# Attention over 16 heads on one core: value matmuls of four heads in four column quarters, normalization and output projection per group of heads

### What is the reference?

```python
x = x + _L0_attn_ref(_layernorm(x), ...)          # 8 blocks of linear attention and feed-forward
x = x + _L0_xattn_ref(ctx_1024, _layernorm(x))    # dynamic time warping
x = x + _L0_ffn_ref(_layernorm(x), ...)           # experts that choose their tokens
x = x + _L1_attn_ref(_layernorm(x), ...)          # the stage that the change touches
x = x + _L1_xattn_ref(_layernorm(x), ctx_1024, ctx_1024, ...)
x = x + _L1_ffn_ref(_layernorm(x), ...)

def _L1_attn_ref(query, Wq, bq, Wk, bk, Wv, bv, Wo, bo, conv_w, conv_b):
    B, S, E, H, KS = (2, 256, 128, 16, 3)
    DH = E // H
    b, s, e = query.shape                          # (2, 512, 128)
    Q = (query @ Wq.T + bq).reshape(b, s, h, dh).transpose(0, 2, 1, 3)
    K = ...                                        # K and V in the same way
    scores = jnp.einsum('bhqd,bhkd->bhqk', Q, K) / np.sqrt(dh).astype(np.float32)
    x = scores.transpose(0, 2, 1, 3).reshape(b * s, h, s)
    x = lax.conv_general_dilated(x, conv_w, window_strides=(1,), padding=[(KS // 2, KS // 2)], ...)
    x = x + conv_b[None, :, None]
    scores = x.reshape(b, s, h, s).transpose(0, 2, 1, 3)
    weights = jax.nn.softmax(scores, axis=-1)
    out = jnp.einsum('bhqk,bhkd->bqhd', weights, V).reshape(b, s, e)
    return out @ Wo.T + bo
```

### Which lines change?

The units stay the same, but are written out one after the other instead of in a loop, with constant indices.

- Value matmuls: those of four heads (a group) are issued together, one chunk of keys at a time for each of the four heads, and head h writes PSUM partitions 32h to 32h+31, which places its weights in column quarter h. A group is weighed in four pieces, laid between the score pairs of the first two units of the next group. Tiles vd and pT have six buffers each.
- Scores: three score pairs instead of two, and scores run two units ahead. The exponentials of a unit get their four biases from one pair of small VectorE operations.
- Taps: from the third unit on, VectorE has no part in them. ScalarE makes the first tap of even units and GpSimd of odd ones, and GpSimd adds both.
- Normalization and projection: for each group, TensorE spreads the reciprocal sums (four matmuls of 32 columns), VectorE multiplies, and four matmuls of 128 columns add the group's part of the projection to a PSUM bank that starts with the residual. The copies of the heads' outputs, their DMAs and the block behind the loop are gone.
- The semaphores of the first stage are cleared and freed behind it. The parameters get 512 columns more (a copy of Wo in another order), the constants 36.

The core of the diff; the removed lines of the attention stage stand in the listing above, and only the added ones are shown here.

```diff
-            sems[name] = ctx.enter_context(nc.semaphore(name))
+            sems[name] = nc.alloc_semaphore(name=name)
...
+            nc.clear_and_free_semaphores([h for n, h in sems.items() if n.startswith("l0")])
...
+        GROUP = 4
+        GROUPS = UNITS // GROUP
+        EACH = GROUPS // B
+        RING = 6
         Q32 = 32
         G4, NR = P // Q32, S // Q32
+        PIECE = NR // 4
...
+        vd = sb("vd", [P, RING, NR, G4 * DH])
+        kc = sb("kc", [P, 4, S])
+        kl, kz = sb("kl", [P, 2, S]), sb("kz", [P, 2, S])
+        prob = sb("prob", [P, 2, NC, S])
+        pT = sb("pT", [P, RING, NC, S])
...
+        sums, rsum = sb("sums", [P, 2, NC * GROUP]), sb("rsum", [P, 2, NC * GROUP])
+        rexp = sb("rexp", [P, NC, GROUP * G4 * DH])
+        norm, on = sb("norm", [P, P]), sb("on", [P, P])
+        wo = sb("wo", [P, G4, EACH * P])
...
+        psS = [g.psum[:, 2 * i:2 * i + 2] for i in range(3)]
+        psO, psX = g.ps[6], g.ps[7]
...
+                def scores(n, p):
+                    half = 2 * n + p
+                    if p == 0:
+                        if n < 2:
+                            pe.wait_ge(s.kcd, n + 1)
+                        else:
+                            pe.wait_ge(s.kc, n - 1)
+                    if half >= 3:
+                        pe.wait_ge(s.exp, 2 * (half - 2))
                     for c in range(2):
                         q0 = (2 * p + c) * P
+                        nc.tensor.matmul(psS[half % 3][:, c], QT[:, n // H, q0:q0 + P], kc[:, n % 4], start=True,
+                                         stop=True).then_inc(s.S, 1)
...
+                def weigh(m, piece):
+                    if piece == 0:
+                        pe.wait_ge(s.T, 2 * GROUP * (m + 1))
+                        pe.wait_ge(s.vd, GROUP * (m + 1))
+                        if m >= 1:
+                            pe.wait_ge(s.on, 2 * m)
+                        if m == 0:
+                            pe.wait_ge(s.V, 2 * NC)
+                    for r in range(piece * PIECE, (piece + 1) * PIECE):
+                        for h in range(GROUP):
+                            n = GROUP * m + h
+                            nc.tensor.matmul(psO[h * Q32:(h + 1) * Q32, 0:P], vd[:, n % RING, r],
+                                             pT[:, n % RING, :, r * Q32:(r + 1) * Q32], start=(r == 0),
+                                             stop=(r == NR - 1))
+                    if piece == 3:
+                        pe.wait_ge(s.rexp, G4 + m + 1)
+                        for c in range(NC):
+                            last = nc.tensor.matmul(psO[:, P + c * Q32:P + (c + 1) * Q32], rexp[:, c], g.C("same32"),
+                                                    start=True, stop=True)
+                        last.then_inc(s.O, 1)
+                def project(m):
+                    pe.wait_ge(s.on, 2 * m + 2)
+                    if m == EACH:
+                        pe.wait_ge(s.out, 1)
+                    e = m % EACH
+                    if e == 0:
+                        nc.tensor.matmul(psX, g.C("ident"), g.xT[:, m // EACH], start=True, stop=False)
+                    for q in range(G4):
+                        last = nc.tensor.matmul(psX.rearrange("p (c g j) -> p g c j", c=NC, g=G4)[:, q],
+                                                wo[:, q, e * P:(e + 1) * P], on[:],
+                                                start=False,
+                                                stop=(e == EACH - 1 and q == G4 - 1))
+                    last.then_inc(s.proj, 1)
...
+                for n in range(UNITS):
+                    m, at = n // GROUP - 1, n % GROUP
+                    for p in range(2):
+                        if n + 2 < UNITS:
+                            scores(n + 2, p)
+                        if n == 0:
+                            pe.wait_ge(s.V, p + 1)
+                            values(g.ps[6 + p], 0, 2 + p)
+                        if n in (1, 2):
+                            if n == 1 and p == 0:
+                                pe.wait_ge(s.nrep1, 1)
+                            pe.wait_ge(s.V, 2 * n + p + 1)
+                            values(g.ps[6 + p], 1, 2 * (n - 1) + p)
+                        if m >= 0 and at < 2:
+                            weigh(m, 2 * at + p)
+                        if m >= 0 and at == 2 and p == 0:
+                            project(m)
+                for piece in range(4):
+                    weigh(GROUPS - 1, piece)
+                project(GROUPS - 1)
...
+                def taps(n):
+                    b = n // H
+                    if n == H:
+                        act.wait_ge(s.QT, 2)
+                    nc.scalar.activation(kc[:, n % 4], KT[:, b, 1:S + 1], ACT.Identity, scale=tap(n, 1)
                                          ).then_inc(s.k1, 1)
+                    if n >= 4:
+                        act.wait_ge(s.kc, n - 3)
+                    nc.scalar.activation(kl[:, n % 2], KT[:, b, 2:S + 2], ACT.Identity, scale=tap(n, 2)
                                          ).then_inc(s.k1, 1)
+                    if n % 2 == 0:
+                        nc.scalar.activation(kz[:, 0], KT[:, b, 0:S], ACT.Identity, scale=tap(n, 0)
+                                             ).then_inc(s.k0, 1)
+                def exps(n):
                     for p in range(2):
+                        act.wait_ge(s.bias, n + 2 if n else p + 1)
                         for c in range(2):
+                            at = (2 * p + c) * GROUP + n % GROUP
+                            nc.scalar.activation(prob[:, n % 2, 2 * p + c], psS[(2 * n + p) % 3][:, c], ACT.Exp,
+                                                 bias=bias[:, n % 2, 2 * p + c:2 * p + c + 1], scale=float(SCALE),
+                                                 accum_out=sums[:, n // GROUP % 2, at:at + 1]).then_inc(s.exp, 1)
...
+                def sum_taps(n):
+                    done = (n - 2) // 2 * 3 + n % 2
+                    if n == H + 1:
+                        pool.wait_ge(s.QT, 2)
+                    if n % 2:
+                        nc.gpsimd.tensor_scalar(kz[:, 1], KT[:, n // H, 0:S], tap(n, 0), None, ALU.mult
+                                                ).then_inc(s.k2, 1)
+                    pool.wait_ge(s.k1, 2 * (n - 2) + 2)
+                    nc.gpsimd.tensor_tensor(kc[:, n % 4], kc[:, n % 4], kl[:, n % 2], ALU.add).then_inc(s.k2, 1)
+                    pool.wait_ge(s.k2, done + 1 + n % 2)
+                    if n % 2 == 0:
+                        pool.wait_ge(s.k0, n // 2)
+                    nc.gpsimd.tensor_tensor(kc[:, n % 4], kc[:, n % 4], kz[:, n % 2], ALU.add).then_inc(s.kc, 1)
+                def diagonal(n):
+                    b, o = where(n)
+                    if n >= RING:
+                        pool.wait_ge(s.O, (n - RING) // GROUP + 1)
+                    nc.gpsimd.tensor_tensor(vd[:, n % RING].rearrange("p r (g d) -> p r g d", g=G4),
+                                            V[:, b, :, o * DH:(o + 1) * DH].unsqueeze(2).broadcast_to([P, NR, G4, DH]),
                                             g.C("diag4").rearrange("p (g d) -> p g d", g=G4).unsqueeze(1
                                                 ).broadcast_to([P, NR, G4, DH]), ALU.mult).then_inc(s.vd, 1)
+                def spread(m):
+                    pool.wait_ge(s.rsum, m + 1)
+                    if m >= 1:
+                        pool.wait_ge(s.O, m)
+                    nc.gpsimd.tensor_tensor(rexp[:].rearrange("p c (h k) -> p (c h) k", h=GROUP),
+                                            rsum[:, m % 2].unsqueeze(2).broadcast_to([P, NC * GROUP, G4 * DH]),
+                                            g.C("diag4").unsqueeze(1).broadcast_to([P, NC * GROUP, G4 * DH]),
+                                            ALU.mult).then_inc(s.rexp, 1)
...
+                def maximum(n, p):
+                    half = 2 * n + p
+                    dve.wait_ge(s.S, 2 * half + 2)
+                    nc.vector.tensor_reduce(mx[:, n % 2, 2 * p:2 * p + 2], psS[half % 3], AX.X, ALU.max
+                                            ).then_inc(s.mx, 1)
+                def negate(n, lo, hi, at):
+                    cb = g.G("conv_b")[:, n % H:n % H + 1]
+                    dve.wait_ge(s.mx, 2 * n + (hi + 1) // 2)
+                    nc.vector.tensor_scalar(mb[:, n % 2, lo:hi], mx[:, n % 2, lo:hi], float(SCALE), cb, ALU.mult,
+                                            ALU.add).then_inc(s.mb, 1)
+                    dve.wait_ge(s.mb, at)
+                    nc.vector.tensor_scalar(bias[:, n % 2, lo:hi], mb[:, n % 2, lo:hi], -1.0, cb, ALU.mult, ALU.add
+                                            ).then_inc(s.bias, 1)
+                def turn(n, p):
+                    dve.wait_ge(s.exp, 4 * n + 2 * p + 2)
+                    if n >= RING and p == 0:
+                        dve.wait_ge(s.O, (n - RING) // GROUP + 1)
```

(190 more changed lines are left out.)

128 lines of the change are left out of this document (10 added, 118 removed).

### What does the profiler show before the change?

The page is one execution under the profiler, slowest core; times in us unless marked ns, Lnnn a source line. Parts: engine busy times, 40 slices in busy tenths (PEclk is TensorE's granted clock), DMA queues, the critical chain, the costliest instruction groups (busy, mean ns, idle before and its releaser), DMA issues. The chain is left out here.

```text
span 830.3 us, 9974 instructions
## 1 busy us (share of the span) xinstructions
PE 629.1 (76%) x2711; PEld 381.9 (46%) x2711; DVE 620.8 (75%) x1660; ACT 460.1 (55%) x1084; POOL 81.3 (10%) x68
## 2 busy tenths in 40 slices
PE   4798899899889863443332735899999999999666
PEld 2365555556555522332111311556666666666332
DVE  1687788778778436999997186598889888888257
ACT  3578777787877543443222210556655565565365
POOL 0000000000000000000000000133333333332000
PEclk9799999999999875555555566999999999999899
DMA  5001101001010003000000000000000000001000
GB/s 205 0 2 38 39 0 38 4 34 38 0 39 1 0 12 38 1 1 1 2 11 11 16 1 0 0 1 1 0 0 0 0 0 0 0 2 45 2 2 25
DMA packets 12553, 12.64 MB, mean 15 GB/s; under 512 B 7475, under 2 KB 10701, under 8 KB 12393
## 3 DMA queue, kind: packets, MB, share of 16 engines
q1 hardware_dynamic: 12329, 11.70, 5.0%
q10 hardware_dynamic: 192, 0.58, 0.2%
HBM read 10.23 MB, written 1.98 MB: 15 GB/s over the span
## 5 line engine op out<-in xcount | busy, mean ns | idle before, releaser
L1095 ACT ACTIVATE at_prob<-banks,at_bias 128x512 f32<-128x512 f32 x128 | 86.8, 683 | 92.9 <-DVE at_bias L1180 92.9
L1052 PEld LDWEIGHTS banks<-at_pT,at_vd 128*32 128x32 f32 x1024 | 109.2, 110 | 24.8 <-issue 23.5
L1037 PE MATMUL banks<-at_kc,at_QT 128*128 128x512 f32 x256 | 118.4, 605 | 1.5 <-DVE at_V L1203 1.5
L1052 PE MATMUL banks<-at_pT,at_vd 128*32 128x128 f32 x1024 | 117.8, 273 | 1.0 <-DVE at_pT L1184 1.0
L1139 POOL TENSOR_TENSOR at_kc<-at_kc,at_kl 128x512 f32<-128x512 f32 x32 | 40.5, 1267 | 632.5 <-DVE at_kc L1168 632.5
L1184 DVE STREAM_TRANSPOSE at_pT<-at_prob 128x1024 f32<-128x1024 f32 x64 | 79.3, 1240 | 14.0 <-ACT at_prob L1095 14.0
L1176 DVE TENSOR_REDUCE at_mx<-banks 128x2 f32<-128x1024 f32 x64 | 78.2, 1221 | 4.9 <-PE banks L1037 2.8
L1037 PEld LDWEIGHTS banks<-at_kc,at_QT 128*128 128x128 f32 x256 | 46.0, 189 | 53.7 <-issue 47.9
L334 PE MATMUL banks<-l_x,l_params 128*128 128x512 f32 x128 | 60.6, 618 | 2.8 <-DVE l_x L484 2.8
L341 PE MATMUL banks<-l_h,l_params 128*128 128x256 f32 x256 | 58.9, 383 | 0.0
L593 PE MATMUL banks<-dtw_R,consts 32*32 32x1 f32 x210 | 27.5, 198 | 36.6 <-DVE dtw_R L670 36.4
(11 more groups left out here) (240 smaller groups left out, 1167.4 us busy)
## 6 DMA issues: line engine op xcount, KB each, us to landing
l_params<-in_l SPq DMA_DIRECT2D x8, 774.5 KB, 4.4
params<-in_params SPq DMA_DIRECT2D x1, 1473.5 KB, 11.6
consts<-in_consts ACTq DMA_DIRECT2D x1, 550.0 KB, 4.7
x_rows<-in_x SPq DMA_DIRECT2D x1, 512.0 KB, 5.6
out<-out_rows SPq DMA_DIRECT2D x2, 256.0 KB, 2.5
scratch_heads<-at_oh SPq DMA_DIRECT2D x8, 56.0 KB
at_oT<-scratch_heads SPq DMA_DIRECT2D x1, 448.0 KB
dtw_D<-scratch_dist SPq DMA_DIRECT2D x2, 174.0 KB, 5.2
```

The costliest lines, as they stand in the source:

```text
L1037: nc.tensor.matmul(psS[p][:, c], QT[:, k % B, q0:q0 + P], kc[:, k % BODY], start=True, stop=True).then_inc(s.S, 1)
L1052: m = nc.tensor.matmul(psO[k % 2][0:G4 * DH, 0:P], vd[:, k % 2, r], pT[:, k % 2, :, r * Q32:(r + 1) * Q32], start=(r == 0), stop=(r == NR ...
L1095: nc.scalar.activation(prob[:, p, c], psS[p][:, c], ACT.Exp, bias=bias[:, p, c:c + 1], scale=float(SCALE), accum_out=sums[:, bass.ds(col, ...
```

### How long did it take before?

| | before |
|---|---|
| time, median of 3 runs | 835.15 us |
| span of the profiled execution | 830.3 us |
| busy TensorE (PE) | 629.1 us, 76% |
| busy weight load (PEld) | 381.9 us, 46% |
| busy VectorE (DVE) | 620.8 us, 75% |
| busy ScalarE (ACT) | 460.1 us, 55% |
| busy GpSimd (POOL) | 81.3 us, 10% |
| instructions | 9974 |

### What was expected?

The prediction took TensorE (7.4 us a unit) as the limit before and VectorE as the next, 5.8 us a unit with waits. 835 - 51 (units) - 3 (tail) = 781; it predicted 782 us, range 766 to 808.

### Faster or slower?

The kernel now needs 2.5% more time.

The changed kernel takes 863.25 us (median of 6 runs), the kernel before 834.36 us in the same comparison. The ratio is 1.0251 (95% interval 1.0173 to 1.0329): about 2.5% slower, where 782 us, a faster kernel, had been forecast. (The medians hold every run; the ratio leaves out four of the changed kernel's six runs, those with the lowest mean granted TensorE clock, 0.817 to 0.820 against 0.842 and 0.824, and without them the slowdown comes out smaller than the medians give.) The profiled execution has a span of 847.1 us against 830.3.

The account below looks back on a forecast made before the run.

Parts of the forecast that it names:

- value matmuls in four column quarters: Attention loop, TensorE: value matmuls of four heads run at once, falling from 3.68 us a unit towards 0.92, or an estimated 1.5.
- quarters that don't overlap: Attention loop and tail: TensorE keeps 7.4 us a unit and the last group's matmuls stand bare; about 855 us, slower 0.11.
- The tail: End of attention: weighing a whole group (3.7 us when the quarters overlap), then normalizing, projecting and adding, about 8 us.
- The 3 us to be gained there: End of attention: 11.3 us (767.60 to 778.87) in the kernel before against about 8 with the new tail.
- The step that failed: Attention loop: VectorE as next limit, about 5.5 us a unit, plus 0.3 allowed, gives 5.8 a unit.
- 0.3 was allowed for the waits: Attention loop: 0.3 us a unit because value matmuls come bunched in two of four units, though the third score pair eases waits.
- GpSimd's load: Attention loop: GpSimd takes over the tap work, three to four operations of 1.27 us, about 5 us a unit.
- VectorE's 5.5 us: Attention loop: two reductions and two transposes, 4.92 us a unit, plus small bias operations and the normalization, about 5.5.
- the 51 forecast: Attention loop: gain over 32 units falling from 7.4 to 5.8 us each, 51 us.

### Why was the prediction wrong?

**The main cause of the slowdown is not any engine's work but chains of waits through engines that execute in order.** The largest runs through the taps: ScalarE made the taps of unit n+3 behind the exponentials of unit n+1, GpSimd's two additions and the scores, maxima and bias of n+3 followed, and so two units could not come faster than this chain. One pair of units in the trace took 16.96 us; on average a unit took 8.1 us where the kernel before took 7.3 (first to last exponential, 252.0 and 226.2 us, over 31 steps). With only the order of taps and exponentials exchanged, TensorE's wait for the taps fell from 47.3 us in all to 0.4, the kernel took 830.4 us instead of 863.3, and the ratio to the kernel before went from 1.0251 to 0.9972.

**What was right.** TensorE set the pace before, and value matmuls in four column quarters run at once: 32 records took 1.08 us at full clock instead of 3.68, all 1024 of them 37.0 us instead of 117.8, or 1.16 us a unit where 0.92 to 1.5 was expected. (The Trainium skill, in "TensorE: Matmul & The Clock Gate", Part 3, gives 2.38x for three column tiles; the 3.4x here is for four.) The rival that the prediction named, quarters that don't overlap, did not occur; it had priced 855 us, and the time of the slowdown came near that for another reason. The tail was sized well: from the last group's first value matmul at 783.66 to the end of the row's residual at 793.05 lie 9.4 us, with 8 forecast. The 3 us to be gained there came out although the old tail was misread: the forecast let it end at 778.87, but the row it used holds two of the projection's four records, and the projection ran to 780.47. From the last exponential's start to the next stage it was 16.0 us before and 12.2 with the change.

**The step that failed** is the one from busy time to a unit's length: VectorE, at about 5.5 us a unit, was taken as the next limit, and 0.3 was allowed for the waits, 5.8 a unit. It added up what each engine does in a unit and took the largest sum. It never followed one unit's data around the engines and asked how many units that chain spans. Three things lay in that gap:

- The two-unit chain through the taps, above. GpSimd's load was forecast rightly, about 5 us a unit, and GpSimd was not full (125 us of 214); its two additions of 1.27 us cost time because they lie in series between ScalarE and TensorE.
- VectorE's wait ahead of each group's normalization, 37.5 us in all. Moved one unit later, this alone brought the ratio from 1.0251 to 1.0120, and from 0.9972 to 0.9736 with the taps exchanged as well.
- Small operations on VectorE that wait for GpSimd's: 916 and 509 ns in the mean where the kernel before had 243 and 254. They were priced at their old length, although the change nearly doubled GpSimd's busy time (81.3 to 153.3 us over the kernel). Moved to ScalarE alone they made no difference clear of the noise (1.0244); with the taps exchanged they were worth 1.6% (0.9972 to 0.9810), and 3.2% once the normalization had also moved (0.9736 to 0.9414). So VectorE's 5.5 us was itself too small: with the taps exchanged and the normalization moved, but these operations left on VectorE, it was busy for 170.2 of 180 us, about 6.4 us a unit.

With all three edits (the taps ahead of the exponentials, the normalization one unit later, the small operations on ScalarE) and the rest of the change kept, the kernel took 781.8 us, and 5.9 us a unit. So something near 5.8 us is within the engines' reach once the small operations have left VectorE; it was not what the order of the work in the change gave. That order was in the diff, and could have been read from it.

That 781.8 falls on the forecast of 782 is partly luck. The unit before was 7.3 us and not 7.4: the sum added the busy times of scores and value matmuls, whose records overlap, as in this stretch of the kernel before, which repeats every 7.24 us.

```profile
744.81 3.70 PE L1037 MATMUL banks<-at_kc,at_QT 128*128 128x512 f32 x8
...
748.44 3.68 PE L1052 MATMUL banks<-at_pT,at_vd 128*32 128x128 f32 x32
...
752.05 3.70 PE L1037 MATMUL banks<-at_kc,at_QT 128*128 128x512 f32 x8
```

The units thus gave back 42.6 us (226.2 to 183.6) and not the 51 forecast, while 6.5 us more came from the start of the stage up to the first exponential (21.4 to 15.0 us in the two traces), for which the prediction had no term.

**TensorE's clock.** The scores' records occupied 140.7 us instead of 118.4 while the granted clock was 0.92 in the attention stretch where it had been 1.00: four of these records took 3.18 us in a stretch at 0.61 (between the levels of 1.2 and 2.4 GHz) and 1.98 at 1.00. The prediction had no term for it. With all three edits it was gone (120.6 us and 1.00), but it did not simply follow TensorE's idle time: with the small operations alone on ScalarE, 54.0 us of idle time ahead of the scores, less than the change's 63.1, went with a clock of 0.83, less than the change's 0.91 (both clocks from 560 to 740 us). No run changed the clock alone, and its share of the loss stays open.

### What carries over to other kernels?

When a change takes the full engine out of the way, the next limit may be a chain rather than an engine: write down which instruction waits for which around one unit, in each engine's own order, add the durations, and divide by the number of units that the chain spans. An engine's slack doesn't help work that stands behind a wait in the same queue, so put an operation whose input comes late behind those whose input is there. And judge such edits together: one that shows no gain while another chain binds may be worth 3% when that one is open.

### What did the runs show of the hardware that had not been expected?

- A VectorE operation of 128x4 elements from SBUF to SBUF took 0.23 us where it started between GpSimd's instructions and up to 1.31 us beside them (one that started inside a GpSimd addition ended at 651.91 us, the addition at 651.88); transposes of 128x1024 elements (1215 ns) and maxima out of PSUM (1209 ns) were not stretched. The same two small operations on ScalarE took 0.30 us each in the mean, with GpSimd as busy.
- Matmuls in the four column quarters, each with weights of its own, leave a record every 34 ns at full clock (1.08 us for 32 records, two to a matmul), where one quarter alone took 115 ns a record; their weight loads, 0.81 us for the 32, fit inside.
